# Matrix transposes of two graph layers moved from TensorE to VectorE and a way through DRAM, with attention one turn later

### What is the reference?

```python
def similarity_layer(h, causal_mask, W_lang, W_grav, W_V, W_O, gate_logit, log_sigma):
    z_l, z_g, v = h @ W_lang.T, h @ W_grav.T, h @ W_V.T
    not_eye = 1.0 - eye(N)
    zn = z_l / maximum(norm(z_l), EPS)
    A_l = maximum(zn @ zn.T, 0.0) * not_eye
    sq = sum(z_g * z_g)
    d2 = maximum(sq + sq.T - 2.0 * z_g @ z_g.T, 0.0)
    A_g = exp(-d2 / (2.0 * exp(log_sigma) ** 2)) * not_eye
    K_l, K_g = row_stochastic(A_l * causal_mask), row_stochastic(A_g * causal_mask)
    w_l = sigmoid(gate_logit)
    K = w_l * K_l + (1.0 - w_l) * K_g
    return (K @ v) @ W_O.T

x = layernorm(x + attention(x, adj))
x = layernorm(x + hop(x, adj, bias))
x = layernorm(x + similarity_layer(x, adj, ...))   # twice, with weights of their own
x = layernorm(x + similarity_layer(x, adj, ...))
```

### Which lines change?

TensorE makes no transposes in the turns any more. VectorE turns blocks of 32 x 32 of the half matrices (`half_transposed`) and of the kernel (`kernel_transposed`) into a tile `turned`; four stores put them into DRAM in runs of 1 KB, one to each of 128 rows, and one load brings them back so that every block lies where the transposed matrix has it. GpSimd adds the returned half to the half in SBUF (`whole_gram`); the exponentials and the cosines then read SBUF instead of PSUM. The column of norms becomes a row by a store of its own and a load that is broadcast to all partitions. ScalarE and GpSimd split the returned kernel (`kernel_high`, `kernel_low`). Attention, residual, layer norm and store of a turn move to the next turn, behind its Gram products; after the last turn they stand alone. The low parts of x move from VectorE to GpSimd, the pair turned ahead is the next instead of the one after it, and the residual is loaded into the tile that is stored.

```diff
+def turned_blocks(out, quarter):
+
+    return out.rearrange("(r s) (q x) -> q s r x", s=BLOCK, q=P // BLOCK)[quarter]
...
-FULL = ("v0", "r0", "v1", "r1", "v2", "h0", "v3",
-        "k0", "l0", "h1", "k1", "l2", "k2", "l1", "k3", "l3", "g0", "g2", "g1", "g3")
-TURNOVER = ("v0", "r0", "v1", "r1", "v2", "h0", "v3", "a0", "a1", "a2", "a3", "b0", "c0", "c1", "b1", "b2", "b3",
-            "k0", "l0", "h1", "k1", "l2", "d0", "d1", "k2", "l1", "k3", "l3",
-            "o0", "o1", "o2", "o3", "g0", "g2", "g1", "g3")
-SHORT = ("v0", "r0", "v1", "r1", "v2", "h0", "v3", "k0", "h1", "k1", "k2", "k3")
+VALUES = ("v0", "v1", "v2", "v3")
+ATTEND = ("k0", "k1", "k2", "k3")
+BEGIN = VALUES + ("l0", "l2", "l1", "l3", "g0", "g2", "g1", "g3")
+FULL = ATTEND + BEGIN
+TURNOVER = ATTEND + VALUES + ("a0", "a1", "a2", "a3", "b0", "c0", "c1", "b1", "b2", "b3",
+                              "l0", "l2", "d0", "d1", "l1", "l3", "o0", "o1", "o2", "o3", "g0", "g2", "g1", "g3")
+SHORT = ATTEND + VALUES
...
-        x_res = sb("x_res", [P, BC, D])
+        halfT = sb("halfT", [P, B, P // BLOCK, NC * 2 * NC, BLOCK])
+        kT = sb("kT", [P, B, P // BLOCK, NC * NC, BLOCK])
+        turned = sb("turned", [P, NC * 2 * C])
+        rows = sb("rows", [P, B, C])
...
+        half_dram = nc.dram_tensor("half_blocks", [B, P, NC * 2 * C], F32).ap()
+        k_dram = nc.dram_tensor("kernel_blocks", [B, P, NC * C], F32).ap()
+        rn_dram = nc.dram_tensor("norm_rows", [B, C], F32).ap()
...
+            def swap_half(u, b):
+                sp.wait_ge(half_turned, BC * (B * u + b + 1))
+                for quarter in range(P // BLOCK):
+                    of = slice(BLOCK * quarter, BLOCK * (quarter + 1))
+                    sp.dma_start(turned_blocks(half_dram[b], quarter),
+                                 turned[of].rearrange("s (r x) -> s r x", r=P // BLOCK)).then_inc(half_out, 16)
+                sp.wait_ge(rn_ready, B * u + b + 1)
+                sp.dma_start(rn_dram[b].rearrange("(p c) -> p c", p=P),
+                             rn[:, NC * b:NC * (b + 1)]).then_inc(rn_out, 16)
+                sp.wait_ge(half_out, BLOCK_LOADS * (B * u + b + 1))
+                sp.dma_start(halfT[:, b].rearrange("p q x t -> p (q x t)"), half_dram[b]).then_inc(halfT_loaded, 16)
+                sp.wait_ge(rn_out, 16 * (B * u + b + 1))
+                sp.dma_start(rows[:, b], rn_dram[b].partition_broadcast(P)).then_inc(rows_loaded, 16)
+
+            def swap_kernel(u, b):
+                sp.wait_ge(k_turned, BC * u + NC * (b + 1))
+                for quarter in range(P // BLOCK):
+                    of = slice(BLOCK * quarter, BLOCK * (quarter + 1))
+                    sp.dma_start(turned_blocks(k_dram[b], quarter),
+                                 turned[of, 0:NC * C].rearrange("s (r x) -> s r x", r=P // BLOCK)).then_inc(k_out, 16)
+                sp.wait_ge(k_out, BLOCK_LOADS * (B * u + b + 1))
+                sp.dma_start(kT[:, b].rearrange("p q x t -> p (q x t)"), k_dram[b]).then_inc(kT_loaded, 16)
+
+            def store(before, pair, b):
+                sp.wait_ge(y_ready, BC * before + NC * (b + 1))
+                sp.dma_start(pair_rows(pair)[:, NC * b:NC * (b + 1)],
+                             s[:, NC * b:NC * (b + 1)]).then_inc(y_stored, 16)
...
+                for b in range(B):
+                    swap_half(u, b)
+                if previous is not None:
+                    for b in range(B):
+                        store(u - 1, previous, b)
+                    sp.wait_ge(y_stored, START + 16 * B * u)
+                sp.dma_start(s[:], pair_rows(pair)).then_inc(xres_loaded, 16)
                 if following is not None:
 
                     sp.wait_ge(xT_ready, ND * u + 2 * ND)
                     operands.load_blocks(sp, following)
+                for b in range(B):
+                    swap_kernel(u, b)
...
+            def whole_gram(u, b):
+                pool.wait_ge(halfT_loaded, 16 * (B * u + b + 1))
+                whole = half[:, NC * b:NC * (b + 1)].rearrange("p c g (m q t) -> p (c g m) q t", q=P // BLOCK, t=BLOCK)
+                nc.gpsimd.tensor_tensor(whole, whole, halfT[:, b].rearrange("p q x t -> p x q t"),
+                                        ALU.add).then_inc(gram_whole, 1)
+
+            def kernel_low(u, b):
+                pool.wait_ge(kT_hi, B * u + b + 1)
+                hi, lo = (kT2[:, h, b].rearrange("p m (c q t) -> p (m c) q t", q=P // BLOCK, t=BLOCK) for h in (HI, LO))
+                nc.gpsimd.tensor_tensor(lo, kT[:, b].rearrange("p q x t -> p x q t"), hi.bitcast(F32),
+                                        ALU.subtract).then_inc(kT_ready, 1)
+
+            def x_low(n, par, t):
+                pool.wait_ge(xT_hi, ND * n + t + 1)
+                nc.gpsimd.tensor_tensor(xT2[par][:, LO, t], x_tr[:, t], xT2[par][:, HI, t].bitcast(F32),
+                                        ALU.subtract).then_inc(xT_ready, 1)
+
+            def turn(u, par, names, layer, ahead):
+                before = names is not BEGIN
+                if ahead:
+                    x_low(u + 1, 1 - par, 0)
+                    x_low(u + 1, 1 - par, 1)
+                norms(u, 0)
+                if ahead:
+                    x_low(u + 1, 1 - par, 2)
+                    x_low(u + 1, 1 - par, 3)
+                norms(u, 1)
+                whole_gram(u, 0)
+                if before:
+                    row_scales(u - 1, 0)
+                    row_scales(u - 1, 1)
+                whole_gram(u, 1)
+                kernel_low(u, 0)
+                kernel_low(u, 1)
...
+            def kernel_high(u, b):
+                act.wait_ge(kT_loaded, 16 * (B * u + b + 1))
+                nc.scalar.activation(kT2[:, HI, b].rearrange("p m (c q t) -> p (m c) q t", q=P // BLOCK, t=BLOCK),
+                                     kT[:, b].rearrange("p q x t -> p x q t"), ACT.Copy).then_inc(kT_hi, 1)
...
-                highs("v0")
+                            x_high(u + 1, 1 - par, t)
+
+                x_highs(0, 1, 2, 3)
                 halves_out(0, 0)
                 halves_out(0, 1)
                 halves_out(1, 0)
                 halves_out(1, 1)
+                if before:
+                    normalise(u - 1, 0)
+                highs("v0")
                 exps(0)
-                highs("v1")
+                if before:
+                    normalise(u - 1, 1)
+                highs("v1", "v2")
                 exps(1)
-                highs("v2", "h0", "v3")
+                highs("v3")
                 if "a0" in names:
                     for name in ("a0", "a1", "a2", "a3", "b0", "b1", "b2", "b3"):
                         half_product_high(order, name)
-                highs("l0", "h1", "l2")
-                normalise(0)
-                highs("l1", "l3", "o0", "o1", "o2", "o3", "g0")
-                x_highs(0, 1)
-                highs("g2")
-                normalise(1)
-                x_highs(2, 3)
-                highs("g1", "g3")
+                highs("l0", "l2", "l1")
+                kernel_high(u, 0)
+                highs("l3", "o0", "o1", "o2", "o3", "g0", "g2", "g1", "g3")
+                kernel_high(u, 1)
...
+                def half_transposed(b):
+
+                    dve.wait_ge(half_ready, 2 * (BC * u + NC * (b + 1)))
+                    if b > 0:
+                        dve.wait_ge(half_out, BLOCK_LOADS * (B * u + b))
+                    elif before:
+                        dve.wait_ge(k_out, BLOCK_LOADS * B * u)
+                    at = turned[:].rearrange("p (r c g m t) -> p m g c r t", r=P // BLOCK, c=NC, g=2, m=NC, t=BLOCK)
+                    for m in range(NC):
+                        for g in range(2):
+                            nc.vector.transpose(at[:, m, g], half[:, NC * b + m, g].rearrange(
+                                "p (c r t) -> p c r t", c=NC, t=BLOCK)).then_inc(half_turned, 1)
+
+                def kernel_transposed(b):
+
+                    dve.wait_ge(k_ready, BC * u + NC * (b + 1))
+                    if b > 0:
+                        dve.wait_ge(k_out, BLOCK_LOADS * (B * u + b))
+                    else:
+                        dve.wait_ge(half_out, BLOCK_LOADS * (B * u + B))
+                    at = turned[:, 0:NC * C].rearrange("p (r m c t) -> p c m r t", r=P // BLOCK, c=NC, m=NC, t=BLOCK)
+                    for c in range(NC):
+                        nc.vector.transpose(at[:, c], t_l[:, NC * b + c].rearrange(
+                            "p (m r t) -> p m r t", m=NC, t=BLOCK)).then_inc(k_turned, 1)
+
+                def scaled_adjacency(b):
+
+                    dve.wait_ge(rows_loaded, 16 * (B * u + b + 1))
+                    for c in range(NC):
+                        nc.vector.tensor_tensor(t_l[:, NC * b + c].rearrange("q (c p) -> q c p", p=P),
+                                                rows[:, b].rearrange("q (p c) -> q c p", p=P),
+                                                adj_off[:, c].rearrange("q (c p) -> q c p", p=P),
```

(204 more changed lines are left out.)

112 lines of the change are left out of this document (48 added, 64 removed).

### What does the profiler show before the change?

The page is one execution under the profiler, slowest core; times in us unless marked ns, Lnnn a source line. Parts: engine busy times, 40 slices in busy tenths (PEclk is TensorE's granted clock), DMA queues, the critical chain, the costliest instruction groups (busy, mean ns, idle before and its releaser), DMA issues.

```text
span 1924.4 us, 32995 instructions
## 1 busy us (share of the span) xinstructions
PE 1884.8 (98%) x9944; PEld 1599.3 (83%) x9944; DVE 1428.9 (74%) x4312; ACT 932.8 (48%) x1914; POOL 463.1 (24%) x493
## 2 busy tenths in 40 slices
PE   6999999999999999999999999999999999999998
PEld 5999999997788888888888888788888888888886
DVE  6888888886577777777777776577777777677775
ACT  4777777775344344444444443344344444443443
POOL 4878787885000000000000000000000000000000
PEclk9999999999999999999999999999999999999999
DMA  2333333345332222223322222332222223322211
GB/s 88 101 110 114 115 112 117 109 146 165 101 76 65 65 65 76 65 76 88 84 68 65 65 67 66 100 76 65 65 65 76 65 76 88 84 68 65 65 45 66
DMA packets 330165, 160.77 MB, mean 84 GB/s; under 512 B 267883, under 2 KB 268651, under 8 KB 330124
## 3 DMA queue, kind: packets, MB, share of 16 engines
q1 hardware_dynamic: 330124, 160.26, 29.8%
HBM read 109.91 MB, written 50.33 MB: 83 GB/s over the span
## 4 chain that ended last, share of the span: by engine, by line
issue 69%; POOL 5%; POOLq 0%; ACT 0%; ACTq 0%
POOL l_rstd L980 2%; POOL l_rn L976 2%; POOL l_nmr L982 0%; POOLq L972 0%; POOLq L979 0%; POOLq L981 0%; POOLq L975 0%; ACT l_s L1054 0%; ACTq L806 0%; POOL l_expo L969 0%; POOL l_unread L971 0%; POOLq L132 0%
## 5 line engine op out<-in xcount | busy, mean ns | idle before, releaser
L1359 PE MATMUL l_ring<-l_wvo,l_xT 128*128 128x512 f32 x1536 | 379.2, 396 | 0.0
L989 ACT ACTIVATE l_uT<-l_ring 128x512 fp32r<-128x512 f32 x256 | 152.6, 596 | 368.0 <-PE l_ring L1405 368.0
L1359 PEld LDWEIGHTS l_ring<-l_wvo,l_xT 128*128 128x128 f32 x1536 | 281.3, 188 | 54.2
L1100 DVE TENSOR_TENSOR l_uT<-l_ring,l_uT 128x512 fp32r<-128x512 f32 x256 | 176.4, 689 | 146.8 <-ACT l_uT L989 146.8
L1434 PE MATMUL wide<-l_uT,l_xT 128*128 128x512 f32 x1024 | 237.3, 389 | 0.0
L1434 PEld LDWEIGHTS wide<-l_uT,l_xT 128*128 128x128 f32 x1024 | 192.2, 188 | 39.9
L980 POOL TENSOR_TENSOR l_rstd<-l_ve,l_expo 128x2 f32<-128x2 f32 x64 | 44.1, 689 | 741.6 <-DVE l_nmean L1285 741.6
L1359 PE MATMUL l_ring<-l_v,l_kT 128*128 128x512 f32 x768 | 198.9, 394 | 0.4 <-DVE l_kT L1100 0.4
L668 PE MATMUL wide<-a_y,a_e 128*128 128x258 f32 x1536 | 193.8, 285 | 0.5 <-POOL a_e L318 0.5
L989 ACT ACTIVATE l_v<-l_ring 128x512 fp32r<-128x512 f32 x128 | 76.6, 598 | 238.1 <-PE l_ring L1359 238.1
L668 PEld LDWEIGHTS wide<-a_y,a_e 128*128 128x128 f32 x1536 | 189.3, 191 | 0.7 <-POOL a_e L318 0.7
(11 more groups left out here) (150 smaller groups left out, 3405.1 us busy)
## 6 DMA issues: line engine op xcount, KB each, us to landing
l_x_tr<-out_x SPq DMA_DIRECT2D x128, 256.0 KB, 4.7
l_x_res<-out_x SPq DMA_DIRECT2D x32, 1024.0 KB, 5.5
out_x<-l_s SPq DMA_DIRECT2D x64, 512.0 KB, 2.8
a_x_in<-in_x SPq DMA_DIRECT2D x32, 512.0 KB, 3.3
a_x_res<-in_x SPq DMA_DIRECT2D x32, 512.0 KB, 4.2
out_x<-a_yout SPq DMA_DIRECT2D x32, 512.0 KB, 2.8
l_stage_a<-in_wl SPq DMA_DIRECT2D x2, 1024.0 KB, 6.0
l_stage_b<-in_wg SPq DMA_DIRECT2D x2, 1024.0 KB, 8.4
```

The source lines that it names most:

```text
L989: nc.scalar.activation(target(name, par)[HI], ring[:, order.bank(name)], ACT.Copy).then_inc(hi_ready, 1)
L1100: nc.vector.tensor_tensor(lo, ring[:, order.bank(name)], hi.bitcast(F32), ALU.subtract).then_inc(ring_free, 1)
L1359: ins = nc.tensor.matmul(ring[:, bank], lhs(l, k), rhs(r, k), start=(n == 0), stop=(n == 3 * len(ks) - 1))
```

### What were the times without the change?

| what | value |
|---|---|
| median of 3 runs | 1928.12 us (1925.74 to 1929.66) |
| profiled execution | 1926.23 us, its span 1924.4 us |
| TensorE matmul busy | 1884.8 us (98%) |
| VectorE busy | 1428.9 us (74%) |
| ScalarE busy | 932.8 us (48%) |
| GpSimd busy | 463.1 us (24%) |
| granted TensorE clock | 0.997 |

### What was predicted before the run?

TensorE was taken to bound the two similarity layers. From 1928 us, 90 for removed transposes came off, 10 for waits and 15 for the last turn were added: 1863 us, between 1828 and 1910.

### Faster or slower?

New time over old: 1.1159, so slower.

The changed kernel takes 2151.2 us (median of 4 runs, 2145.9 to 2153.91) where the kernel before took 1926.93 us beside it: a ratio of 1.1159, with a 95% interval of 1.1132 to 1.1185. It is slower by 224 us. The profiled execution has a span of 2152.1 us.

A forecast was written before the change was run, and what follows sets the result against it.

The forecast's parts named there:

- 28 transposes a turn leave TensorE, 90 us in all: TensorE, each turn: 16 half-Gram, 4 row-norm and 8 kernel transposes go, 0.10 us each; 2.8 us a turn over 32 turns.
- Attention has a whole turn of slack, so the swap of the kernel costs nothing: Kernel's way through DRAM: attention, its reader, has a whole turn of slack; the sum holds no term for this swap.
- 0.3 us of waits a turn: Allowance for waits in each turn, since VectorE works in fixed order with its second half nearly full; 10 us in all.
- One swap lands in about 7 us: DRAM swap of halves: a 512 KB store lands in 2.8 us and a 1 MB load in 5.5.
- VectorE stops at the whole matrix: Slower case: swaps several us longer, four banks full, TensorE waits 3.5 us or so a turn; about 1965 us; slower 0.14.
- the forecast said 18: Whole matrix there at about 18 us into the turn, half ready at some 6; VectorE's order asks at about 20.
- VectorE gives up about as much as it takes on, and its waits are small: VectorE's load in each turn: work dropped and added about equal, some 31 us busy of a 40 us turn.
- The last turn costs 15 us: End of the run: no later turn to hide behind, so TensorE idles about 15 us, estimated from the swap times.

### Why was the prediction wrong?

The main cause: the changed kernel put waits for transfers into the fixed orders of the engines that free TensorE's banks. Above all ScalarE waits for the first graph's kernel to come back from DRAM, 9.5 us in the turn looked at and 343 us in the whole run, ahead of the last copies out of the four banks of PSUM that TensorE fills in turn; all four fill, and TensorE stops. With that wait taken away (the kernel split as it stands in SBUF, all transfers kept) the time fell from 2151.2 to 2005.0 us. With the order of the waits mended and all of the work and traffic left, it was 1939.6 us, so 212 of the 224 us lost were order. (The first of these two runs computes attention with the kernel not turned; the second computes the whole layer.)

- *28 transposes a turn leave TensorE, 90 us in all.* Right for TensorE's own work, and a little more: a turn took 43.08 us before, and its 176 remaining matmuls at 0.227 us each are 39.9, which makes 3.1 us a turn, about 100 us over 32 turns.
- *Attention has a whole turn of slack, so the swap of the kernel costs nothing.* This is the step that failed. Attention does have the slack (TensorE had no wait for the split kernel above 0.6 us before the last turn), but it isn't the first reader of the returned kernel. ScalarE splits it, and its order has that split ahead of the copies of the last l projection and of all g projections in the same turn. What counts is not when the data is needed at last, but which instruction of an ordered engine waits for it and what stands behind that one.
- *0.3 us of waits a turn.* It was 9.4 us (49.35 less 39.9). Of this 6.2 us are idle time (TensorE's projections waited 185.0 us in 30 turns), and most of the rest is the slow clock behind the waits: in the turn looked at four matmuls then took 0.43 us each, at a granted clock of 0.57.
- *One swap lands in about 7 us.* From the end of VectorE's turning the kernel took 9.0 us (1047.3 to 1056.3), though a store and a load of it land in 1.8 and 2.6 us in the median. One engine issues all transfers in order, and it waited for the outputs to land and then spent 7.3 us on issuing the block loads before it came to the kernel's stores, 2.2 us late; four stores, issued behind the block loads, then took 4.2 us until the last had landed. The two halves of the same turn took 9.3 and 12.2 us, from turned to the start of GpSimd's addition. With those block loads moved ahead of that wait, and nothing else changed, the time was 2090.5 us.
- *VectorE stops at the whole matrix*, named as the way to be slower, at 1965 us. That is not what happened: in the turn looked at the first graph's matrix was whole 19.5 us into the turn (the forecast said 18), VectorE came for it at 28.6, and the whole trace has no wait of VectorE for it. The banks did fill and TensorE did wait, but in other ways. The lesser one is the 1.8 us in the l projections: GpSimd computes the row scales of the layer norm behind its first addition, ScalarE waited 11.3 us for them ahead of its copies of the values, and VectorE needs these copies to free the banks; then VectorE lost 2 us more beside GpSimd's second addition (two multiplications in 2.81 us that took 0.74 alone). This did not set the time: with the row scales moved ahead of the addition that wait was gone, the later one grew from 3.2 to 5.5 us, and the time stayed at 2146.9 us. So full banks were foreseen, but from the wrong wait, and with too small a size.
- *VectorE gives up about as much as it takes on, and its waits are small.* It was busy for 116 us more over the run, 3.6 us a turn. And once ScalarE's wait was away, VectorE's waits stood there: it could not turn the second graph's kernel before the first one's had left the staging tile, 25 us in 13 waits between 600 and 1200 us. With a half of the tile for each the time fell from 2004.95 to 1951.1 us.
- *The last turn costs 15 us.* The idle time was sized about right, 17.8 us while TensorE waits for the last kernel, but from the first Gram product of this turn to the end it takes 57.9 us, 24 more than before. The sum also left out the turn between the layers, 94.8 us for 75.5: TensorE waits 15 us there for the next layer's weights, whose loads are issued behind the kernel's swap.

Even in the best order that was run, the change did not pay: 30 turns of 42.32 us instead of 43.08 save 23 us, and the turn between the layers (90.0 us) and the end (57.0 us) take 14 and 24 us more. Why these turns are still 2.4 us above TensorE's 39.9 was not settled: half of it, 1.2 us a turn, is idle time, nearly all of it waits for VectorE's low parts, and no run took them apart.

### What carries over to other kernels?

When a result takes a detour through DRAM, look for its first reader, not for the last one who needs it: put the instruction that waits for the load behind everything in its engine's order that frees a buffer for the bottleneck. Do the same for the queue that issues the transfers, where a long issue or a wait for a landing holds up every transfer behind it. And mending one wait of several can show nothing as long as a later one still ends when it did; take the one away that ends last.

### What did the runs show of the hardware?

TensorE's granted clock was 1.00 in the similarity layers before and 0.95 after; behind a wait of 3.35 us matmuls took 0.38 to 0.43 us instead of 0.227, at a granted clock of 0.57 from 1009.48 to 1012.70 us, which is the lower of its two levels (1.2 GHz) for most of that stretch. So the waits cost more than they lasted: 9.4 us were lost in a turn with 6.2 us of waiting on TensorE. The Trainium skill (TensorE: Matmul & The Clock Gate, Part 1) says that the throttled clock is the default and that activity lifts it; the trace agrees, in that the granted clock was 0.57 behind that wait and 0.99 from 1012.70 to 1042 us, while matmuls ran on.

The issues of the block loads, whose runs are 128 bytes long, held the queue for 7.29 us (four of 256 KB), while a load of 512 KB with a row of 4 KB to each partition was issued in 0.34 us.

VectorE is held up by GpSimd in some operations. The two multiplications of two SBUF operands that met GpSimd's addition took 2.81 us together; the other graph's in the same turn, with GpSimd idle, took 0.74. GpSimd's and VectorE's timelines of the changed kernel:

```profile
1014.17 2.48 DVE L1255 STREAM_TRANSPOSE l_x_tr<-l_x_tr 128x512 f32<-128x512 f32 x4
...
1038.32 2.39 POOL L1050 TENSOR_TENSOR l_half<-l_half,l_halfT 128x1024 f32<-128x1024 f32 x1 [4.25 <-DMA l_halfT<-half_blocks]
...
1038.52 2.81 DVE L1362 TENSOR_TENSOR l_t_l<-l_rows,l_adj_off 128x256 f32<-128x256 f32 x2
...
1047.79 0.74 DVE L1362 TENSOR_TENSOR l_t_l<-l_rows,l_adj_off 128x256 f32<-128x256 f32 x2
```

The pair ended 0.6 us after the addition. The four transposes at 1014.17 ran beside subtractions on GpSimd without loss (2.48 us for four, and none of the 128 of the trace took more than 0.71 us), and VectorE's subtractions out of PSUM took 0.69 us at most, with GpSimd or without. The Trainium skill (SBUF — State Buffer, SBUF: two separate sides) tells of a port pair that VectorE and GpSimd share, locked for a whole instruction, also by a VectorE operation with two inputs in SBUF against a GpSimd operation that reads SBUF; the rows of the addition and of the pair beside it agree.
